# The gate matrix of a mixture-of-experts stage, computed by GpSimd between its gathers of results

**Profile.** One profiled execution on the slowest core, in us unless ns is written; L12 is line 12 of the kernel. 1 busy time (PEld: TensorE's weight loads), 2 busy tenths in 40 slices (PEclk: granted clock), 3 DMA queues, 4 the chain that ended last, 5 costly groups with the idle time before them and its releaser, 6 DMA issues. The chain is left out here.

```text
span 1104.4 us, 19178 instructions
## 1 busy us (share of the span) xinstructions
PE 943.0 (85%) x5518; PEld 700.9 (63%) x5518; DVE 674.6 (61%) x2010; ACT 545.6 (49%) x1364; POOL 489.6 (44%) x627
## 2 busy tenths in 40 slices
PE   7958869698799999859999999979995379999973
PEld 4645545365566666647766776758784269999951
DVE  5845656376396979648777776732335854333356
ACT  5646757477242424338777777742223015555520
POOL 6013545344678788912123332441201167444575
PEclk9979989899899999959999999999997559999985
DMA  7457653531758576889777778727633715445554
GB/s 232 162 164 228 210 161 118 145 120 59 227 217 305 220 274 244 309 234 235 199 198 194 201 202 215 192 88 191 196 125 98 235 49 164 134 135 131 145 170 128
DMA packets 151223, 200.25 MB, mean 181 GB/s; under 512 B 24626, under 2 KB 93009, under 8 KB 151122
## 3 DMA queue, kind: packets, MB, share of 16 engines
q1 hardware_dynamic: 139362, 175.38, 51.7%
q0 software_dynamic: 6048, 16.52, 6.0%
q10 hardware_dynamic: 5712, 7.13, 2.2%
HBM read 121.37 MB, written 77.46 MB: 180 GB/s over the span
## 5 line engine op out<-in xcount | busy, mean ns | idle before, releaser
L695 DVE CUSTOM_DVE_ANT_0 rope_x<-a_sc,keep_mask_qk 128x512 bf16<-128x512 f32 (+3 forms) x256 | 112.8, 487 | 81.7 <-PE a_sc L590 57.9
L962 DVE CUSTOM_DVE_ANT_0 a_sm<-a_sc,keep_mask_qk 128x512 f32<-128x512 f32 (+3 forms) x256 | 118.4, 483 | 64.5 <-PE a_sc L878 60.7
L950 ACT ACTIVATE a_probs<-a_sm,a_neg 128x512 f32<-128x512 f32 (+3 forms) x256 | 140.1, 552 | 8.6 <-DVE a_neg L962 8.5
L877 PE MATMUL a_sc<-a_ka,a_qa 128*128 128x512 f32 (+3 forms) x256 | 97.2, 380 | 25.8 <-POOL a_ka L859 18.0
L859 POOL CAST a_ka<-a_ka 64x512 fp32r<-64x512 f32 x64 | 38.9, 609 | 178.0 <-DMA a_qa<-qs 177.1
L1253 POOL TENSOR_TENSOR rope_rot<-rope_wqkv 128x512 f32<-128x512 f32 x64 | 94.3, 1492 | 32.1 <-DVE rope_wqkv L1318 32.1
L883 PE MATMUL a_tp<-keep_ident,a_probs 128*128 128x128 f32 x640 | 104.5, 280 | 0.0
L1809 POOL DMA_INDIRECT ex_y<-an,keep_ids x78 | 75.2, 964 | 62.6 <-PE ex_tb L1848 53.4
L590 PE MATMUL a_sc<-rope_km,rope_qm 128*128 128x512 f32 (+3 forms) x256 | 69.2, 352 | 36.7 <-DMA rope_qm<-keep_mask_qk 33.2
L883 PEld LDWEIGHTS a_tp<-keep_ident,a_probs 128*128 128x128 f32 x640 | 74.6, 141 | 25.6 <-issue 17.4
L1923 DVE COPY ex_w<-keep_w 128x514 f32 x78 | 33.5, 430 | 92.8 <-ACT ex_hid L1893 90.5
(11 more groups left out here) (262 smaller groups left out, 2115.7 us busy)
## 6 DMA issues: line engine op xcount, KB each, us to landing
a_qa<-qs SPq DMA_DIRECT2D x128, 128.0 KB, 3.8
ks<-rope_rot SPq DMA_DIRECT2D x48, 256.0 KB, 3.2
qs<-rope_rot SPq DMA_DIRECT2D x48, 256.0 KB, 2.1
ye<-ex_ysb SPq DMA_DIRECT2D x78, 128.0 KB, 2.1
rope_qm<-qs SPq DMA_DIRECT2D x64, 128.0 KB, 2.6
rope_km<-ks SPq DMA_DIRECT2D x128, 64.0 KB, 2.3
qs<-rope_qm SPq DMA_DIRECT2D x32, 256.0 KB, 2.6
vs<-rope_vout SPq DMA_DIRECT2D x16, 512.0 KB, 3.3
```

Source lines behind the costliest of these rows:

```text
L695: return dve.tensor_tensor_reduce(out=junk[:, JUNK[qb]:JUNK[qb] + n], in0=src, in1=c.mask_qk[:, S - n:S], scale=1.0, scalar=-3e38, op0=ALU ...
L877: pe.matmul(out[:, 0:n], qa[:, sl, P * qb:n], ka[:, sl, 0:n], start=True, stop=False)
L950: act.activation(probs[:, h % PR, rows(qb)], sm[:, h % SM, rows(qb)], ACT.Exp, bias=neg[:, h % 2, qb:qb + 1], scale=-1.0, accum_out=sums[: ...
L962: return dve.tensor_tensor_reduce(out=sm[:, h % SM, rows(qb)], in0=src[:, 0:n], in1=c.mask_qk[:, S - n:S], scale=-1.0, scalar=3e38, op0=AL ...
```

**Timings so far.**

- median of 3 runs: 1105.08 us (1103.24 to 1107.25)
- profiled execution, own time: 1106.15 us
- its span: 1104.4 us
- mean granted clock of PE: 0.918
- PE busy: 943.0 us (85%)
- DVE busy: 674.6 us (61%)
- ACT busy: 545.6 us (49%)
- POOL busy: 489.6 us (44%)
- gathers of results, L1821: 48, of median 949 ns, first at 1035.4 us, last at 1096.3 us of the span

**Task.**

```python
aff = jax.nn.softmax(logits, axis=-1)
topv, topi = jax.lax.top_k(aff, K_ACT)                      # K_ACT = 3
gates = jnp.sum(jax.nn.one_hot(topi, E_R, dtype=aff.dtype) * topv[..., None], axis=-2)   # E_R = 31
h = jax.nn.gelu(jnp.einsum('bsd,edh->besh', an, re_w1) + re_b1[None, :, None, :], approximate=False)
routed = jnp.einsum('bse,besh,ehd->bsd', gates, h, re_w2) + jnp.einsum('bse,ed->bsd', gates, re_b2)
return shared + routed + an + attn_out
```

**Change tried.** The five operations on the gate matrix leave DVE's loop over the expert tiles. POOL does them, one behind the three gathers of each of the first five token tiles, and writes the products over the one-hot rows `c.oh` in place of the first two ring buffers. POOL no longer waits for `gate_ready` ahead of the gathers; the signal now comes behind the gathers of the fifth token tile.

```diff
--- before.py
+++ after.py
@@ -1778,7 +1778,6 @@
         ADDS = TOPK + 1
         y = a.sb("y", [P, RING, TOPK, D])
         xg = y[:, FREE:RING, :, :].rearrange("p i k d -> p (i k) d")
-        picked = y[:, 0:2, :, :].rearrange("p i k d -> p (i k d)")[:, 0:TOPK * TILES * E].rearrange("p (k i e) -> p k i e", k=TOPK, i=TILES)
         w1 = a.sb("w1", [P, 2, DC * FF + MC])
         xT, hid = a.sb("xT", [P, 2, DC, P]), a.sb("hid", [P, 2, MC, P])
         ysb = a.sb("ysb", [P, YR, D])
@@ -1804,6 +1803,18 @@
 
         @block.gpsimd
         def _(pool):
+            def gate_part(r):
+
+                if r < TOPK:
+                    pool.tensor_tensor(c.oh[:, r, :, :], c.oh[:, r, :, :], c.gates[:, :, r:r + 1].to_broadcast([P, TILES, E]), ALU.mult)\
+                        .then_inc(picked_k, 1)
+                elif r == TOPK:
+                    pool.wait_ge(picked_k, TOPK)
+                    pool.tensor_tensor(gate[:, :, :], c.oh[:, 0, :, :], c.oh[:, 1, :, :], ALU.add).then_inc(picked_k, 1)
+                elif r == TOPK + 1:
+                    pool.wait_ge(picked_k, TOPK + 1)
+                    pool.tensor_tensor(gate[:, :, :], gate[:, :, :], c.oh[:, 2, :, :], ALU.add).then_inc(gate_ready, 1)
+
             for n in range(NT):
                 ge(pool, turned, n - XR + 1)
                 pool.indirect_dma_start(out=xg[:, n % XR, :], out_offset=None, in_=t["an"],
@@ -1811,7 +1822,6 @@
 
             tiles = pool.value_load(c.experts[0:1, P - 1:P], min_val=TOK * TOPK // P, max_val=NT)
             pool.wait_ge(ye_done, tiles)
-            pool.wait_ge(gate_ready, 1)
             pool.nop(nofuse=True)
             for i in range(TILES):
                 if i == FREE:
@@ -1821,6 +1831,7 @@
                     pool.indirect_dma_start(out=y[:, i % RING, k, :], out_offset=None, in_=t["ye"],
                                             in_offset=bass.IndirectOffsetOnAxis(ap=c.slots[:, k, i:i + 1], axis=0))\
                         .then_inc(fetched[i % RING], 16)
+                gate_part(i)
 
         @block.sync
         def _(sp):
@@ -1904,18 +1915,6 @@
 
         @block.vector
         def _(dve):
-            def gate_part(r):
-
-                if r < TOPK:
-                    dve.tensor_tensor(picked[:, r, :, :], c.oh[:, r, :, :], c.gates[:, :, r:r + 1].to_broadcast([P, TILES, E]), ALU.mult)\
-                       .then_inc(picked_k, 1)
-                elif r == TOPK:
-                    dve.wait_ge(picked_k, TOPK)
-                    dve.tensor_add(gate[:, :, :], picked[:, 0, :, :], picked[:, 1, :, :]).then_inc(picked_k, 1)
-                elif r == TOPK + 1:
-                    dve.wait_ge(picked_k, TOPK + 1)
-                    dve.tensor_add(gate[:, :, :], gate[:, :, :], picked[:, 2, :, :]).then_inc(gate_ready, 1)
-
             dve.wait_ge(c.w1_in, 16 * c.w1_loads)
             for r in range(NT):
                 e = dve.value_load(c.experts[0:1, r:r + 1], min_val=0, max_val=E - 1)
@@ -1923,8 +1922,6 @@
                 dve.tensor_copy(w1[:, r % 2, :], c.w1[:, bass.ds(e, 1), :].rearrange("p o n -> p (o n)")).then_inc(w_copied, 1)
                 dve.wait_ge(turned, r + 1)
                 dve.tensor_copy(xT[:, r % 2, :, :].rearrange("p k n -> p (k n)"), tb[r % 2][:, 0:DC * P]).then_inc(x_copied, 1)
-                if r >= 8:
-                    gate_part(r - 8)
             for i in range(TILES):
                 dve.wait_ge(fetched[i % RING], 16 * TOPK * (i // RING + 1))
                 for k in range(TOPK):
```

**After the run.** Run time stayed within half a per cent, up by 0.38%.

The changed kernel takes 1108.56 us in the median (1103.03 to 1112.8, 27 runs), the kernel before 1104.35 us (1100.31 to 1107.25, 27 runs). The ratio is 1.0038 with a 95% interval of 1.0026 to 1.0049: 4.2 us slower, between 2.9 and 5.4 us. The forecast was 1112.5 us with a range from 1109.5: the direction was right, the size too large.

What follows compares the result with a forecast made beforehand. The prediction took POOL's chain of result gathers to bound the end: 1105 us before, plus 7.5 us for five operations of 1.4 us with some 0.1 us of issue each, gave 1112.5 us, range 1109.5 to 1116.

Steps and rivals of the forecast that it cites:

- Taking the operations away from DVE gives back nothing.: Expert-tile loop: PE bounds it and DVE idles another 0.63 us, so removing five operations of 0.67 us gains nothing.
- The end hangs on POOL's gathers, and DVE catches up with them.: Tail: POOL's 48 result gathers, every 1.25 to 1.3 us, set the end; DVE's additions catch up with delayed gathers.
- Five operations of 1.4 us, each with 0.1 us of issue, add 7.5 us to POOL's chain of gathers.: Tail: five POOL operations on 128x496 values between result gathers delay the last gather and the end by 7.5 us.
- Where the 1.4 us came from.: Size per POOL operation: from a 128x512 row, 1.30 us median and 1.81 at worst, taken as 1.26 to 1.75 us.
- the presumption that DVE slows POOL: POOL's 128x512 row: its spread from 1.30 us median to 1.81 presumably depends on what DVE does beside it.
- The starting value: Whole kernel before the change: the prediction started from 1105 us.
- The gate matrix comes about 2 us late at PE.: Tail, second path: matrix ready about 1062.3, PE's transposes some 2 us later than 1060.23; shorter than POOL's path.
- The rival, that the operations hide beside the gathers' descriptors,: Tail: POOL's arithmetic fits beside descriptor writing, time stays at 1105 us; chance of within 0.3% was 0.06.

**Why the prediction was right in direction and wrong in size.**

The change puts five POOL operations on 128x496 values between the gathers that bring the experts' results back, and those gathers set the end of the kernel. That is the main cause of the measured 4.2 us (2.9 to 5.4): from the first to the last result gather POOL needs 65.34 us instead of 60.87, 4.47 us more, while the time from the last gather to the end is the same. With the same five operations on POOL moved between the gathers for the expert tiles the stretch was 60.98 us and the time that of before (ratio 1.0000, 0.9975 to 1.0025). With five such operations added to the kernel before, and DVE's own left alone, it was 64.96 us (ratio 1.0027, 1.0004 to 1.0050). With five more added to the changed kernel it was 70.48 us (ratio 1.0074, 1.0043 to 1.0105).

- **Taking the operations away from DVE gives back nothing.** Right. DVE's five operations of 0.67 us stood in idle time; after the change the weight copies wait 1.22 us for ACT instead of 0.63, and the tiles stay 1.98 us apart.
- **The end hangs on POOL's gathers, and DVE catches up with them.** Right. DVE's waits for gathered rows grew from 5.5 us in sum to 9.8 us, by 4.3 us, about what the kernel lost.
- **Five operations of 1.4 us, each with 0.1 us of issue, add 7.5 us to POOL's chain of gathers.** This is the step that failed: the mechanism was right, and the term was mis-sized, 7.5 us where the stretch grew by 4.47 us. The operations took 5.6 us together, not 7.0: the two sums 1.24 and 1.26 us, the three products 1.04 us, since one input is a gate repeated 31 times (with two full inputs they took 1.25 us). And the issue time was not added but saved: a gather comes 0.16 us behind an arithmetic operation instead of 0.30 us behind a gather, so the idle time fell by 0.8 us where 0.5 had been added. The gathers took 0.5 us less in sum; they took 46.6 to 47.0 us in all four kernels with operations between them and 47.5 and 47.6 us in the two without, and why is not shown.
- **Where the 1.4 us came from.** The nearest row, a POOL operation on 128x512 values in another stage, had a median of 1.30 us and a maximum of 1.81 us, and the prediction went above the median on the presumption that DVE slows POOL. The row was called a product; its line subtracts and adds, with two full inputs, so it is the price of the sums (1.30 us scaled to 496 values is 1.26 us) and not of the products. The presumption holds in that row's own stage: two such operations with no DVE instruction beside them took 2.49 us, and most pairs with DVE at work about 3.0 us. Between the result gathers it failed: with five more additions on POOL each still took 1.24 us beside DVE's additions of results, and it was DVE that was held up. Why the one stage differs from the other is open.
- **The starting value** was 0.7 us high: 1105.08 us is the median of three executions, 1104.35 us that of 27. So of the 3.9 us between forecast and measured time 0.7 us are of the start and the rest of the term.
- **The gate matrix comes about 2 us late at PE.** Wrong, without consequence. It followed from the same oversized term: PE began its transposes 24.8 us behind the first result gather, before as after, for POOL's last sum ended at 1051.82, 0.67 us ahead of PE's start.
- **The rival, that the operations hide beside the gathers' descriptors,** did not come about: all that is saved is 0.14 us of the gap behind each operation.

**What to carry to other kernels.**

The question for work that moves to another engine is what that engine does at that moment, not how busy it is over the span: POOL was idle more than half the time and still bounded the last 60 us, while some 100 us earlier it waited for PE on every tile and took the same five operations with 0.9 us lost in the expert tiles and nothing that shows in the time. Before a term is sized by a row of another stage, look at what that row computes, and with how many full inputs, and split it by what ran beside it: here the median was 1.30 us, the mean 1.49 us, and an operation with DVE idle took 1.25 us. Then subtract the issue gap that the new instruction replaces. Where executions differ by more than the change is worth, compare the stretch between two events of the stage in question, not the spans.

**What the hardware showed beside this.**

POOL's arithmetic holds up DVE. A 128x514 copy of DVE took 0.43 us alone and 1.40 us when it started 0.16 us behind an addition of POOL in the changed kernel:

```profile
1043.84 0.43 DVE L1922 COPY ex_w<-keep_w 128x514 f32 x1 [1.22 <-ACT ex_hid L1904]
...
1045.81 1.40 DVE L1922 COPY ex_w<-keep_w 128x514 f32 x1 [1.21 <-ACT ex_hid L1904]
```

It ended at 1047.21, 0.30 us after POOL's addition (1045.65 to 1046.91), and cost nothing, since the copy had slack. With the operations between the expert gathers one copy took 2.13 us and three tiles lost 0.9 us together. The Trainium skill, "SBUF — State Buffer", section "SBUF: two separate sides", says that DVE in a two-port mode, or with two inputs in SBUF against a POOL instruction that reads it, shares one pair of ports with POOL as an exclusive lock for a whole instruction, and that whoever starts first holds it. The traces agree that DVE waits for the whole of POOL's instruction, on both kinds: the copy, and DVE's three additions with two inputs in SBUF, 2.87 us instead of 1.52 with five more additions on POOL. On who starts first the recorded starts do not bear it out: in the changed kernel a copy that starts at 1035.93, 0.07 us ahead of POOL's product, took 1.41 us and ended 0.30 us after the product.

A gather alone does not hold the copy up. With the operations between the expert gathers, the copy of 2.13 us began 0.44 us into a gather and would, at 0.43 us, have ended 0.15 us before POOL's addition started; one that began 0.42 us into a gather with no arithmetic behind it (937.00) took 0.43 us. Why the first was held before the addition's recorded start is not shown.

The reverse happens too, in the stage of the row on 128x512 values. Timeline of POOL and DVE of the kernel before:

```profile
313.75 2.99 POOL L1253 TENSOR_TENSOR rope_rot<-rope_wqkv 128x512 f32<-128x512 f32 x2 [1.49 <-DVE rope_wqkv L1318]
...
314.85 0.76 DVE L1059 TENSOR_TENSOR rope_rot<-rope_rot,rope_qm 128x512 fp32r<-128x512 f32 x1
...
342.79 2.49 POOL L1253 TENSOR_TENSOR rope_rot<-rope_wqkv 128x512 f32<-128x512 f32 x2
```

No DVE instruction ran during the last pair, and it took 0.50 us less. That DVE's operation with two inputs is the one that holds POOL up was not tested.

The Trainium skill, "GPSIMD Engine Reference", section 3.1, gives about 2.6 cycles for each element with two inputs and 1.2 GHz in its example, an estimate of 1.07 us for 496 elements before dispatch. The measured 1.24 to 1.26 us, dispatch included, are compatible with that. The products with the repeated gate, at 1.04 to 1.05 us with dispatch, lie below it.
